# Reordering the first two pairs and the gate work of a fused GNN/GRU block, with the normalisation's moments moved from VectorE to GpSimd

## What was changed

- A second buffer for the n argument, one for each half of a pair.
- GpSimd forms the moments (`x_moments(i)`, eight small operations) from `i = 4` on, that is for pairs 3 to 7; the copy on VectorE is called from there on no more.
- On ScalarE, in each iteration, the two `gates_rz` tanhs and the seeds of the third unit stand ahead of `x_normed(s + 2, 0)`, and the seeds of the fourth unit ahead of `gate_n`.
- In the iterations of pairs 2 to 7, VectorE runs `n_gate_in(s, 0)` between `a1_low_sums` and `a1_low_phases`.
- The orders of the end of `first_pair` and of `iteration(1)` are new, on ScalarE and VectorE; half of pair 2's normalisation goes to VectorE. In `iteration(1)` VectorE now runs `z_side(0, 1)`, `n_side(0, 1)`, `phase_sums(2)` after `conv_low`, then `n_gate_in(1, 0)`, `n_gate_in(1, 1)`, then `x_stats(3, *)`.

```diff
--- before.py
+++ after.py
@@ -109,8 +109,9 @@
         pre = [placed(2 * VC) for _ in range(2)]
         conv_f = placed(PC)
         t_rz = placed(2 * GC).rearrange("n (g c) -> n g c", c=2 * D)
-        n_buf = placed(GC).rearrange("n (g d) -> n g d", d=D)
+        n_bufs = [placed(GC).rearrange("n (g d) -> n g d", d=D)]
         h_rows = placed(PC).rearrange("n (b d) -> n b d", d=D)
+        n_bufs.append(placed(GC).rearrange("n (g d) -> n g d", d=D))
         later[0] = GRU_AT + 9 * D - 2 * PC
         x_slots = [sb(f"x_slot{i}", [N, PB, D])[:, :, :] for i in range(2)]
         x_slots += [placed(PC).rearrange("n (b d) -> n b d", b=PB) for _ in range(2)]
...
@@ -243,6 +245,12 @@
         def slots(s, u):
             first = units(s)[u].start % GB
             return slice(first, first + units(s)[u].stop - units(s)[u].start)
+
+        def unit_buf(s, u):
+            return n_bufs[units(s)[u].start // GB][:, slots(s, u), :]
+
+        def side_buf(s, i):
+            return n_bufs[sides(s)[i].start // GB][:, side_slots(s, i), :]
 
         def gate_bank(s, b):
             if s == NP - 1 and b >= GB:
...
@@ -414,7 +422,28 @@
             pool.wait_ge(gate_bias_in, 16 * 4)
             pool.tensor_tensor(gate_bias[:, RZ_COL:HN_COL], gate_bias[:, RZ_COL:HN_COL], hidden_bias[:, :], ALU.add
                                ).then_inc(gate_bias_ready, 1)
-            for t in range(2, NP):
+            norm_rstd(3, 2, slice(0, PB))
+
+            def x_moments(i):
+
+                pool.wait_ge(stats_ready, PB * i)
+                wait(pool, xnorm_ready, PB * (i - 1))
+                even, odd = stats[:, :, 1], stats[:, :, 4]
+                pool.tensor_tensor(halves_sum[:, :], even, odd, ALU.add).then_inc(parts_ready, 1)
+                pool.tensor_tensor(halves_diff[:, :], even, odd, ALU.subtract).then_inc(parts_ready, 1)
+                pool.tensor_tensor(sq_sum[:, :], stats[:, :, 2], stats[:, :, 5], ALU.add).then_inc(parts_ready, 1)
+                pool.wait_ge(parts_ready, 3 * (i + 1))
+                pool.tensor_tensor(diff_sq[:, :], halves_diff[:, :], halves_diff[:, :], ALU.mult).then_inc(parts2_ready, 1)
+                pool.tensor_scalar(sq_mean[:, :], sq_sum[:, :], 1.0 / D, EPS, ALU.mult, ALU.add).then_inc(parts2_ready, 1)
+                pool.tensor_scalar(neg_mean[:, :], halves_sum[:, :], -0.5, None, ALU.mult).then_inc(mean_ready, 1)
+                pool.wait_ge(parts2_ready, 2 * i + 1)
+                pool.tensor_scalar(diff_sq[:, :], diff_sq[:, :], 0.25, None, ALU.mult).then_inc(quarter_ready, 1)
+                pool.wait_ge(quarter_ready, i - 3)
+                pool.wait_ge(parts2_ready, 2 * (i + 1))
+                pool.tensor_tensor(var_eps[:, :], diff_sq[:, :], sq_mean[:, :], ALU.add).then_inc(vareps_ready, 1)
+
+            for t in range(3, NP):
+                x_moments(t + 1)
                 norm_rstd(t + 1, t, slice(0, PB))
 
         @block.scalar
...
@@ -639,31 +668,30 @@
                 gate_seed(0, 2)
                 gate_seed(0, 3)
                 h_nodes(0, 0)
-                h_nodes(0, 1)
+                message_relu(1)
                 gates_rz(0, 0)
                 conv1_out(1, 1)
                 gate_seed(0, 4)
                 gate_seed(0, 5)
-                message_relu(1)
                 dist_sides_out(1)
                 gates_rz(0, 1)
                 gate_seed(0, 6)
                 gate_seed(0, 7)
+                gate_n(0, 0)
                 edges(1, 0)
                 edges(1, 1)
                 a1_high_sums(1)
                 x_normed(2, 0)
-                x_normed(2, 1)
-                gate_n(0, 0)
                 nmp_high(1, 0)
+                gates_rz(0, 2)
                 nmp_high(1, 1)
-                gates_rz(0, 2)
-                gates_rz(0, 3)
                 h_columns(2, 0)
                 h_columns(2, 1)
+                gates_rz(0, 3)
                 a1_high_phases(1)
                 h_flat(2, 0)
                 h_flat(2, 1)
+                h_nodes(0, 1)
 
             def iteration(s):
                 t = s + 1
...
@@ -678,7 +706,8 @@
                     h_flat(t, 0)
                     h_flat(t, 1)
                 g_scaled(s)
-                h_nodes(s, 0)
+                if s > 1:
+                    h_nodes(s, 0)
                 if ahead:
                     conv1_out(t, 0)
                     message_relu(t)
...
@@ -691,25 +720,29 @@
                 if not ahead:
                     gate_seed(s, GB)
                     gate_seed(s, GB + 1)
-                h_nodes(s, 1)
+                if s == 1:
+                    h_nodes(s, 0)
+                else:
+                    h_nodes(s, 1)
                 conv_high(s, 0)
                 conv_high(s, 1)
                 if ahead:
                     a1_high_sums(t)
                     a1_high_phases(t)
-                if s + 2 < NP:
-                    x_normed(s + 2, 0)
                 gates_rz(s, 0)
                 gates_rz(s, 1)
                 if ahead:
                     gate_seed(s, GB)
                     gate_seed(s, GB + 1)
+                if s == 1:
+                    h_nodes(s, 1)
+                if s + 2 < NP:
+                    x_normed(s + 2, 0)
+                gate_seed(s, GB + 2)
+                gate_seed(s, GB + 3)
                 gate_n(s, 0)
                 if ahead:
                     nmp_high(t, 0)
-                gate_seed(s, GB + 2)
-                gate_seed(s, GB + 3)
-                if ahead:
                     nmp_high(t, 1)
                 if s + 2 < NP:
                     x_normed(s + 2, 1)
...
@@ -745,6 +778,8 @@
 
             def x_stats(s, k):
                 dve.wait_ge(x_in[s % 4][k], x_count(s))
+                if s > 3:
+                    dve.wait_ge(vareps_ready, s + 1)
                 for b in range(k * GB, (k + 1) * GB):
                     dve.bn_stats(stats[:, b, :], x_slots[s % 4][:, b, :]).then_inc(stats_ready, 1)
 
...
@@ -766,11 +801,15 @@
                 dve.scalar_tensor_tensor(var_eps[:, graphs], diff_sq[:, graphs], 0.25, sq_mean[:, graphs], ALU.mult,
                                          ALU.add).then_inc(vareps_ready, 1)
 
-            def x_normed_first(k):
-                dve.wait_ge(rstd_ready, k + 1)
-                dve.wait_ge(mean_ready, k + 1)
+            def x_normed(s, k):
+                dve.wait_ge(rstd_ready, s + 2 if s else k + 1)
+                dve.wait_ge(mean_ready, s + 2 if s else k + 1)
+                if s > 0:
+                    dve.wait_ge(hT_done, 2 * s)
+                    dve.wait_ge(msg_done, 3 * s)
+                    dve.wait_ge(xnorm_ready, PB * s + GB * k)
                 for b in range(k * GB, (k + 1) * GB):
-                    dve.tensor_scalar(x_norm[:, b, :], x_slots[0][:, b, :], neg_mean[:, b:b + 1], rstd[0][:, b:b + 1],
+                    dve.tensor_scalar(x_norm[:, b, :], x_slots[s % 4][:, b, :], neg_mean[:, b:b + 1], rstd[s % 3][:, b:b + 1],
                                       ALU.add, ALU.mult).then_inc(xnorm_ready, 1)
 
             def h_low(t, k):
...
@@ -912,13 +951,13 @@
 
             def n_hidden(s, u):
                 dve.wait_ge(rz_ready, unit_count(s, u))
-                wait(dve, y_ready, side_before(s, u))
-                dve.scalar_tensor_tensor(n_buf[:, slots(s, u), :], t_rz[:, slots(s, u), 0:D], 1.0,
+                wait(dve, y_ready, side_count(s - 1, 1 if u > 1 else 0))
+                dve.scalar_tensor_tensor(unit_buf(s, u), t_rz[:, slots(s, u), 0:D], 1.0,
                                          gate_cols(s, u, HN_COL, GC), ALU.add, ALU.mult).then_inc(hn_ready, 1)
 
             def n_argument(s, u):
                 dve.wait_ge(hn_ready, unit_count(s, u))
-                hidden = n_buf[:, slots(s, u), :]
+                hidden = unit_buf(s, u)
                 dve.scalar_tensor_tensor(hidden, hidden, 0.5, gate_cols(s, u, N_COL, N_COL + D), ALU.mult, ALU.add
                                          ).then_inc(npre_ready, 1)
 
...
@@ -1088,47 +1127,61 @@
                 conv_low(0, 1)
                 dist_sides(1)
                 n_gate_in(0, 0)
+                phase_sums(1)
                 x_stats(2, 0)
                 x_stats(2, 1)
+                n_gate_in(0, 1)
                 x_moments(3, 3 * PB, slice(0, PB))
-                n_gate_in(0, 1)
-                phase_sums(1)
                 adj_transposed(1, 0)
                 adj_transposed(1, 1)
+                z_times_h(0, 0)
+                z_times_n(0, 0)
                 masked_edges(1, 0)
                 masked_edges(1, 1)
                 a1_low_sums(1)
+                x_normed(2, 1)
                 nmp_low(1, 0)
+                n_gate_in(0, 2)
                 nmp_low(1, 1)
-                z_side(0, 0)
-                n_side(0, 0)
-                n_gate_in(0, 2)
 
             def iteration(s):
                 t = s + 1
                 ahead = t < NP
-                n_gate_in(s - 1, 3)
-                if ahead:
```

(70 more changed lines are left out.)

## The computation

```python
h = maximum(layernorm(x), 0)                              # x: (64, 128, 128)
xc = transpose(h)                                         # channels x nodes
a1 = relu(bn1(conv1d(xc, conv1_w)))                       # one tap
x_conv = relu(bn2(conv1d(a1, conv2_w, pad=8)) + xc)       # 17 taps
s = h @ w_se.T + b_se                                     # 3 numbers a node
A = exp(-|s_n - s_m|^2) * adj
x_nmp = A @ relu(h @ w_msg.T + b_msg)
gi = concat(x_conv, x_nmp) @ w_ih.T + b_ih
gh = h @ w_hh.T + b_hh
r, z = sigmoid(gi_r + gh_r), sigmoid(gi_z + gh_z)
n = tanh(gi_n + r * gh_n)
out = x + (1 - z) * n + z * h
```

## The kernel as it stood

| what | value |
|---|---|
| time, median of 3 | 320.04 us (318.26 to 320.65) |
| the profiled execution's own time | 319.59 us |
| its span | 317.6 us |
| PE busy | 289.7 us (91%) |
| DVE busy | 268.6 us (85%) |
| ACT busy | 229.6 us (72%) |
| POOL busy | 29.0 us (9%) |
| granted TensorE clock, mean | 0.989 |
| PE idle before a third unit, at 102.80, 138.13, 173.47, 208.80, 243.30 us | 1.17, 1.16, 1.16, 1.17, 0.34 us |
| PE idle in the end of `first_pair`, at 61.88, 65.58, 69.49, 74.08 us | 0.51, 0.28, 1.01, 1.55 us |
| one step of `z_side` or `n_side` on 128x512 (L934, L941, L951, L958) | 0.69 us |
| `phase_sums` (four additions, from 85.05 us) | 0.42, 0.43, 0.70, 0.43 us |
| GpSimd 128x8 product L399, at 60.02, 34.71 and 98.08 us | 0.20, 0.44, 0.96 us |

### Profiler output for the unedited kernel

The page is one execution under the profiler, slowest core; times in us unless marked ns, Lnnn a source line. Parts: engine busy times, 40 slices in busy tenths (PEclk is TensorE's granted clock), DMA queues, the critical chain, the costliest instruction groups (busy, mean ns, idle before and its releaser), DMA issues. The chain is left out here.

```text
span 317.6 us, 6223 instructions
## 1 busy us (share of the span) xinstructions
PE 289.7 (91%) x2110; PEld 279.4 (88%) x2110; DVE 268.6 (85%) x653; ACT 229.6 (72%) x442; POOL 29.0 (9%) x34
## 2 busy tenths in 40 slices
PE   7978579987898999989998999989999999999991
PEld 6777569877798999989998999989999999999990
DVE  6799999789998699977998699977999698866465
ACT  1766699879578887697678878688679867858241
POOL 4400400200004000400003000400010000000000
PEclk9999999997999999999999999999999999999997
DMA  6992069183048300952057300941067210011002
GB/s 215 208 218 49 1 160 212 29 190 76 0 108 180 114 2 0 212 131 58 1 128 168 102 3 22 217 124 38 0 137 160 71 33 2 1 36 33 2 0 66
DMA packets 28834, 27.86 MB, mean 88 GB/s; under 512 B 2538, under 2 KB 20468, under 8 KB 28676
## 3 DMA queue, kind: packets, MB, share of 16 engines
q1 hardware_dynamic: 27848, 27.01, 36.9%
q0 software_dynamic: 96, 0.07, 0.5%
q10 hardware_dynamic: 860, 0.40, 0.5%
HBM read 23.27 MB, written 4.19 MB: 86 GB/s over the span
## 5 line engine op out<-in xcount | busy, mean ns | idle before, releaser
L1173 PE MATMUL banks<-a_hi,w_hi 128*128 128x248 f32 (+2 forms) x328 | 93.7, 286 | 8.7 <-DVE w_lo L969 3.6
L1174 PE MATMUL banks<-a_lo,w_hi 128*128 128x248 f32 (+2 forms) x328 | 91.2, 278 | 0.0
L1175 PE MATMUL banks<-a_hi,w_lo 128*128 128x248 f32 (+2 forms) x328 | 91.1, 278 | 0.0
L1173 PEld LDWEIGHTS banks<-a_hi,w_hi 128*128 128x128 f32 x328 | 62.0, 189 | 11.3 <-issue 8.1
L1174 PEld LDWEIGHTS banks<-a_lo,w_hi 128*128 128x128 f32 x328 | 62.1, 189 | 0.6
L1175 PEld LDWEIGHTS banks<-a_hi,w_lo 128*128 128x128 f32 x328 | 61.8, 189 | 0.0
L579 ACT ACTIVATE banks<-gate_bias 128x512 f32<-128x512 f32 x64 | 35.3, 599 | 3.8 <-DVE place L922 3.8
L395 POOL TENSOR_TENSOR rstd<-var_eps,halves 128x8 f32<-128x8 f32 (+1 forms) x9 | 18.0, 1998 | 205.3 <-DVE var_eps L766 205.3
L916 DVE SCALAR_TENSOR_TENSOR place<-place,banks 128x256 f32<-128x256 f32 (+1 forms) x33 | 13.6, 411 | 22.7 <-ACT place L584 22.5
L584 ACT ACTIVATE place<-banks 128x512 f32<-128x512 f32 (+1 forms) x33 | 18.4, 575 | 18.2 <-PE banks L1309 15.0
L554 ACT ACTIVATE conv_hi<-place 128x512 fp32r<-128x512 f32 x16 | 16.8, 1141 | 17.4 <-DVE place L903 17.4
(11 more groups left out here) (154 smaller groups left out, 708.4 us busy)
## 6 DMA issues: line engine op xcount, KB each, us to landing
adj_in<-in_adj SPq DMA_DIRECT2D x64, 256.0 KB, 6.2
place<-in_x SPq DMA_DIRECT2D x32, 64.0 KB, 3.1
out<-x_slot SPq DMA_DIRECT2D x32, 64.0 KB
out<-place SPq DMA_DIRECT2D x30, 64.0 KB
x_slot<-in_x SPq DMA_DIRECT2D x28, 64.0 KB, 2.4
place<-in_L_gnn_conv_w SPq DMA_DIRECT2D x1, 1088.0 KB, 7.1
place<-in_L_gnn_w_ih SPq DMA_DIRECT2D x1, 384.0 KB, 7.1
x_slot<-in_x ACTq DMA_DIRECT2D x4, 64.0 KB, 2.4
```

Of the source, the lines that this page charges most:

```text
L1173: pe.matmul(out, w_hi[:, mat, :], hi, start=start, stop=False)
L1174: pe.matmul(out, w_hi[:, mat, :], lo, start=False, stop=False)
L1175: final = pe.matmul(out, w_lo[:, mat, :], hi, start=False, stop=stop)
```

## Measured

The kernel now needs 1.1% more time.

The changed kernel takes 322.43 us (median of 7, 321.49 to 322.82) against 319.08 us for the kernel before in the same comparison. The ratio is 1.0106, with a 95% interval of 1.0083 to 1.0129: 3.35 us, or 1.1%, slower. The profiled spans are 320.7 and 317.6 us.

What follows compares the result with a forecast made beforehand. The prediction took TensorE to set the time. Losses of 3.5, 7.5 and about 0.8 us, minus gains of 3.8 and 1.3, gave +6.7 us and 326.5 us, range 320 to 333.

Steps and rivals of the forecast that it cites:

- the gain in pairs 0 and 1: Start of iteration 1 and end of the first pair: common part ahead of distances closes most of 1.39 us; 1.3 us won.
- The gain of the later pairs: Pairs 2 to 5: tanhs no longer queue behind the normalisation, gaps of 1.16, 1.16, 1.17 and 0.34 us close, 3.8 us.
- The third unit loses 3.5 us.: Pair 1: a1 copies wait for phase sums before the first tanh; third unit starts near 106.3 instead of 102.80 us.
- The fourth unit waits about 7.5 us for pair 3's statistics and normalisation.: Pair 1: seeds follow late statistics, GpSimd operations and normalisation; unit near 117 us, TensorE ready at 109.5; 7.5 us, 4 to 12.
- 0.8 us of knock-on at the next transposes.: Transposes after pair 1's late units: about 0.8 us of further delay added to the sum.
- The forecast's other side: Small operations at 0.20 us and early reliefs in pairs 0 and 1: new waits cost only about 5 us, time 318 us.

## Looking back

### Why the slowdown was foreseen, and why it came out half as large

The forecast was 326.5 us, by its sum 6.7 us more than before. The time rose by 3.35 us, from 319.08 to 322.43 us. The direction and the main mechanism held. The step that failed is the gain in pairs 0 and 1, put at 1.3 us and measured at 6.24. The gain of the later pairs was also put too low, and a stretch at half clock was left out. These errors partly cancel, which helped the time to land inside the stated range of 320 to 333 us.

**The main cause.** The gates of a pair come in four units. TensorE can start a unit only when ScalarE has filled its PSUM bank with the bias (the seed), and for the third and fourth unit the seed waits for tanhs on ScalarE and n arguments on VectorE. In the iteration of pair 1, VectorE's phase sums of pair 2 and statistics of pair 3 come too late for ScalarE's fixed order, and TensorE stands idle for 5.02 and 6.28 us before the third and fourth unit. With both steps back in their old places the changed kernel takes 310.39 us instead of 322.43. With the phase sums alone put back it takes 318.01 us, with the statistics alone 313.76 us. So these two placements cost more than the whole rest of the change brings.

**"The third unit loses 3.5 us."** Right. The chain was read as the low parts of the convolution (`conv_low`), four steps of 0.69 us, the sums, two a1 copies, then the tanh. The gap grew from 1.17 to 5.02 us, by 3.85. With the sums ahead 0.55 us of it was left.

**"The fourth unit waits about 7.5 us for pair 3's statistics and normalisation."** Right: the gap is 6.28 us (4 to 12 were stated), and vanishes when the statistics alone stand earlier. With the phase sums put back, where the third unit runs at full clock, it is 7.76 us. How much of it is GpSimd's was left open by the forecast: the eight operations took 5.2 us there (102.15 to 107.35 us) and 1.9 us an iteration later. With these moments on VectorE at the same late place the gap was 2.81 us.

**"0.8 us of knock-on at the next transposes."** It did not appear; they start without a gap at 117.44 us. What the sum left out instead is the clock. In the changed kernel the granted clock behind both gaps is half, the lower of the two levels (1.2 instead of 2.4 GHz). The windows of the changed kernel: from and to in us, the length, busy times of PE, PEld, DVE, ACT, POOL (with the number of instructions), granted clock, the DMA share and GB/s:

```profile
100.00:103.00 3.00, 2.59 (x8) 2.59 (x9) 2.97 (x11) 2.45 (x6) 0.85 (x1) 0.54 0.50 141
104.00:105.00 1.00, 1.00 (x8) 0.98 (x6) 1.00 (x2) 0.00 (x0) 1.00 (x1) 1.00 0.44 130
111.00:117.00 6.00, 5.41 (x17) 5.41 (x18) 3.33 (x6) 4.60 (x11) 0.00 (x0) 0.50 0.00 0
```

Matmuls of 384 columns follow each other every 0.32 us in the slow stretches and every 0.175 us otherwise. The two units take 4.9 and 5.85 us instead of 3.2 each: 4.3 us in all. All but 0.2 of it is the clock (at full clock with a gap behind it, as with the phase sums put back, the third unit takes 3.4 us). Idle (10.1 us more) and longer units (4.3) make the 14.4 us that this stretch grew by, where 11.8 us were forecast. But not all of the slow clock cost time. The fourth unit's start hangs on a chain of VectorE, GpSimd and ScalarE that does not pass through the third unit. With the phase sums put back the third unit ran at full clock, and the wait behind it was 7.76 instead of 6.28 us, with its chain otherwise the same and 4.2 us earlier. So the slow matmuls of the third unit (1.5 us) only filled a wait, and it is those of the fourth (2.6 us) that lengthened the run.

**"The reorderings of pairs 0 and 1 bring 1.3 us."** This is the step that failed. They brought 6.24 us, by the start of pair 2's aggregation (93.45 instead of 99.69 us). The gaps of 0.51, 0.28, 1.01, 1.55 and 1.39 us of the kernel before, 4.74 together, became 0.35 and 0.52. The forecast counted on most of the 1.39 us and named no price and no obstacle for the other four, which its own table lists; with most of the 1.39 us in the 1.3, they were put at nothing without a reason. What happened is that VectorE stopped setting TensorE's pace. ScalarE had been relieved of the second half of `h_nodes`, of half a normalisation and of a wait of 2.86 us for `n_side`. On VectorE six of the eight `z_side` and `n_side` steps of pair 0 and the distances no longer stand ahead of the common part of the convolution, which TensorE waits for. The common part on VectorE, and the matmuls that follow it on TensorE, in the kernel before (these matmuls start at 83.95 us, behind the gap of 1.39):

```profile
83.06 0.74 DVE L876 SCALAR_TENSOR_TENSOR place<-banks,bn_scale,place 128x512 f32<-128x512 f32 x1
```

and in the changed kernel:

```profile
75.92 0.75 DVE L915 SCALAR_TENSOR_TENSOR place<-banks,bn_scale,place 128x512 f32<-128x512 f32 x1 [1.63 <-PE banks L1236]
...
77.81 0.28 PE L1234 MATMUL banks<-a_hi,w_hi 128*128 128x256 f32 x1
```

Here VectorE waits 1.63 us for TensorE and no longer the other way round, and by this point 6.14 of the 6.24 us are won.

A slow stretch on TensorE went away as well. The windows of the kernel before, then of the changed one:

```profile
75.00:79.00 4.00, 3.96 (x18) 3.65 (x18) 3.48 (x6) 4.00 (x10) 0.00 (x0) 0.57 0.02 4
```

```profile
75.00:79.00 4.00, 4.00 (x35) 3.83 (x35) 2.98 (x17) 2.09 (x4) 0.00 (x0) 1.00 0.00 0
```

The matmuls in the two windows are not the same ones, so their numbers do not compare. The same sixteen message matmuls do, in the kernel before and in the changed one:

```profile
74.08 3.30 PE L1257 MATMUL banks<-w_ms,x_norm 128*128 128x132 f32 x16 [1.55 <-ACT x_norm L492]
```

```profile
71.51 1.96 PE L1318 MATMUL banks<-w_ms,x_norm 128*128 128x132 f32 x16
```

With the few matmuls behind them that are slow too, TensorE needed 4.87 us before (from 74.08 to 78.95 us) and 2.85 after (from 71.51 to 74.36), 2.0 us less. In the old order this slow stretch cost nothing. With the later pairs' order alone, where pairs 0 and 1 are as before, it ran at full clock, and TensorE still resumed at 83.94 us (83.95 before), with a gap of 2.62 instead of 1.39 us, because VectorE's common part came no earlier. What each of the moves in pairs 0 and 1 is worth was not measured. That all of them together bring 4 us or more is inferred: the later pairs' order alone gives 314.43 us, and the changed kernel with its two late steps put back 310.39 us.

The forecast's other side had named this very step, early reliefs that let TensorE arrive sooner everywhere, but coupled it with new waits of only 5 us. The reliefs came, and the waits did not shrink.

**"The later pairs bring 3.8 us, the sum of their gaps."** They brought 4.94 us. A visible gap of 1.16 us was worth 1.44 us of an iteration. The first matmul behind the gap also takes 0.45 instead of 0.34 us; that this and the refilling of the pipeline make the difference is an argument, not a measurement. The order alone in the kernel before took 314.43 us against 318.71, with all moments on VectorE and one buffer for the n argument. So the gain is the order's, and neither moving the moments to GpSimd nor the second buffer is needed for it.

**The sum redone.** -6.24 in pairs 0 and 1, +14.46 in the third and fourth unit of pair 1, -4.94 in the later pairs: +3.28 us. Against the forecast the first term is off by 4.9 us and the last by 1.1, both towards a faster kernel. The middle one is off by 2.7 us the other way, about what the half clock of the fourth unit costs (2.6).

### What to carry to other kernels

When a step is moved later on one engine, ask which instruction of a second engine's fixed order waits for it, and what unrelated work stands behind that instruction: here tanhs and seeds waited behind a1 copies and a normalisation that TensorE did not need yet. Price a TensorE gap of several microseconds with the slow matmuls behind it, but count only those that no later wait swallows: here 4.1 us of slowdown followed the two gaps, and 2.6 of it lengthened the run. And when a change takes work off the chains that TensorE waits for, price each relief by name: the forecast put 1.3 us on reliefs worth 6.24, and this was the larger error.

### What the runs showed of the hardware

A GpSimd addition on 128x8 took 0.21 us alone (at 132.61 us) and 3.16 us when it started at 102.15 us, and ended at 105.3 us, as VectorE's run of three instructions with two SBUF inputs ended (L839, L844, L973, 101.98 to 105.23 us). In the run with the phase sums put back it was 3.16 us again (97.92 to 101.08 us). The power on 128x8 took 2.86 us beside the same VectorE instructions (in the run with pair 3's moments on VectorE) and 1.67 us in every pair of the changed kernel. The Trainium skill, page "SBUF — State Buffer", section "SBUF: two separate sides", says that VectorE with two SBUF inputs and a GpSimd operation that reads SBUF exclude each other for a whole instruction. The trace agrees as far as the GpSimd operation ended only when VectorE's did, but here that took three VectorE instructions in a row, not one. It need not be so: in the kernel before, a product on 128x8 that started at 98.08 us beside one such instruction (L800, 97.46 to 98.98 us) took 0.96 us and ended at 99.04, though the next one (L805) followed at once. Why the two cases differ no run shows.

The granted clock fell around a gap of 2.81 us (preceded by one of 5.02) as well as around gaps of 5 to 8 us, and in the profiled execution of the kernel before behind a gap of 1.55 us (preceded by one of 1.01). In another kernel with the same instructions there (later pairs reordered alone) it stayed at 1.00 between 74 and 79 us and fell at 84 us, behind a gap of 2.62 us. Behind a gap of 5.02 us the third unit's matmuls took 1.5 us longer in the changed kernel; with the statistics put back, behind one of 5.03 us, the slow stretch lasted on through the fourth unit and took 2.6 us. So the same code can meet the slow level at different places and for different lengths, and a forecast can give the cost only as a range.
